# Layernorms batch by batch, and a grouped attention loop turned per score bank, in an eight-layer kernel on Trainium2

## The chip, the cores and the metric

The kernel runs on the 8 cores of one Trainium2 chip. Each core computes 2 of the 16 batches with the same program, and no core waits for another. The metric is the device time of the slowest core, in microseconds (us). TensorE (PE) multiplies and transposes, VectorE (DVE) and ScalarE (ACT) do elementwise work and read PSUM, GpSimd (POOL) helps, and SyncE (SP) issues DMAs. PSUM has 8 banks of 512 float32 columns. Engines meet through semaphores only: each runs its own list of instructions in order, and an instruction that waits holds all that is listed behind it on its engine.

## The reference

Eight residual layers, alternating attention and feed-forward, each on a layernorm of the running sum `x` (16 batches, 100 tokens, 256 wide). The context has 1444 tokens per batch.

```python
def _layernorm(x, axis=-1, eps=1e-05):
    m = jnp.mean(x, axis=axis, keepdims=True)
    v = jnp.var(x, axis=axis, keepdims=True)
    return (x - m) / jnp.sqrt(v + eps)

x = x + _L0_xattn_ref(_layernorm(x, axis=-1), ctx_2048, ...)   # 32 heads of 8
x = x + _L0_ffn_ref(_layernorm(x, axis=-1), ...)               # experts
x = x + _L1_xattn_ref(_layernorm(x, axis=-1), ctx_2048, mask)  # one wide head
x = x + _L1_ffn_ref(_layernorm(x, axis=-1), ...)               # experts
x = x + _L2_xattn_ref(_layernorm(x, axis=-1), ctx_2048, ...)   # grouped attention
x = x + _L2_ffn_ref(_layernorm(x, axis=-1), ...)               # experts
x = x + _L3_xattn_ref(_layernorm(x, axis=-1), ctx_2048, ...)   # one wide head
x = x + _L3_ffn_ref(_layernorm(x, axis=-1), ...)               # quantised layer
```

The grouped attention, with 16 query heads of 128 and 4 key and value heads:

```python
q = rms_norm((x @ Wq).reshape(B, S, 16, 128), q_norm_w)
k = rms_norm((ctx @ Wk).reshape(B, S_enc, 4, 128), k_norm_w)
v = (ctx @ Wv).reshape(B, S_enc, 4, 128)          # k and v repeated for groups of 4 heads
probs = softmax(einsum('bqhd,bkhd->bhqk', q, k) * 128 ** -0.5)
out = einsum('bhqk,bkhd->bqhd', probs, v).reshape(B, S, 2048) @ Wo
```

## The kernel before, in words

The program is a list of stages: `a0` (32 heads), `m0` (experts), `w1` (wide attention), `m1`, `g2` (grouped attention), `m2`, `p3` and `w3` (projections and wide attention), `q3`. A stage has one function per engine, and each engine runs the stages' functions one after the other, so the order of all work is written by hand. The sum of the layers stays in SBUF as `X` (100 tokens by 2 batches by 256).

**Layernorms** (class `Layernorm`). VectorE does `bn_stats` for both batches, then `bn_aggr` for both; ScalarE forms the reciprocal root of both variances with one Ln and one Exp; VectorE normalises batch 0 and batch 1 into `xn`; TensorE transposes both; the result is copied into `XT`, in the expert stages both batches by VectorE. While the chain runs, TensorE multiplies an identity a fixed number of times (`keep_warm`, L130, counts `WARM_LN` and `WARM_TURNED`). An expert stage (`mixture`) ends with one ScalarE copy `yt` of both batches (L1108), transposes into one bank and one addition to `X` (L1190).

**Grouped attention** (`grouped_attention`). Per batch, 16 items (12 key tiles of up to 128 tokens and 4 query groups) are projected, normalised and turned, and 12 value tiles are projected (`project_values`); values are kept as a high and a low float16 part. Then 16 heads follow in steps. In step s TensorE does, in this order: the scores of head s into three banks (`scores`, L1924, 512, 512 and 420 columns, three products each for the high and low parts), the 12 transposes of head s-1's probabilities into three banks of 5, 5 and 2 tiles (`transpose`, L1934), value projections in steps 0 to 2, from step 5 on in odd steps the output of a pair of heads (`output`, L1961), and half of a pair's value products (`values`, L1948, 18 of them). VectorE takes the maximum of each score bank (`maximum`, L2117), then the greatest of the three, and from it the bias of the exponential (L2122); ScalarE forms exp in two instructions (`exps`, L2026, over bank 0 and over banks 1 and 2) with the row sums in accumulators. Turned probabilities are copied by ScalarE as high parts (`probabilities_high`, L2037); VectorE subtracts for the low parts (`probabilities_low`, L2129). Every second step VectorE adds two heads' outputs to `X` (`add`, L2136 to L2146), each divided by its row sum. The last five steps of batch 0 are interleaved with the first five items of batch 1.

The orders of a step on VectorE and ScalarE are:

```python
# VectorE
if s < H2:              maximum(s, b)
if 1 <= s < H2 + 1:     probabilities_low(s - 1, b, range(2))
if 5 <= s < H2 + 5 and s % 2 == 1: add((s - 5) // 2, b)
if 1 <= s < H2 + 1:     probabilities_low(s - 1, b, range(2, NB))
# ScalarE
if 5 <= s < H2 + 5 and s % 2 == 1: outputs_out((s - 5) // 2, b)
if 1 <= s < H2 + 1:     probabilities_high(s - 1, b, range(2))
if s < H2:              exps(s, b)
if 1 <= s < H2 + 1:     probabilities_high(s - 1, b, range(2, NB))
```

## Time and profile before

| | us |
|---|---|
| median of 3 runs | 626.84 (626.42 to 627.55) |
| the profiled execution | 625.34 |
| its span on the slowest core (core 2) | 623.4 |
| spans of the eight cores | 613.0 to 623.4 |
| TensorE busy | 583.9 (94%) |
| VectorE busy | 433.4 (70%) |
| ScalarE busy | 339.2 (54%) |

The page counts an engine as busy while an instruction is in it. Matmuls overlap, and the page models their ends, so the distance from one start to the next tells how long TensorE is taken by a matmul. Grouped attention lasts from about 252 to 516 us of the span: projections of batch 0 to 293.7, its heads to about 377, projections of batch 1 to about 424, its heads to 516. The granted TensorE clock there is 1.00 of full speed (2.4 GHz) in every stretch of these windows.

### The profile page before, as it was taken

The page shows a single profiled execution, that of the slowest core. Times are in us where ns is not written, and L with a number is a line of the kernel's source. Part 1 is how long each engine was busy: PE and PEld are TensorE (multiplying, and loading weights), DVE is VectorE, ACT ScalarE, POOL GpSimd, SP SyncE. Part 2 cuts the span into 40 slices and gives each one's busy share as a digit, 9 for nine tenths or more (in the row PEclk, how much of TensorE's full clock was granted, in tenths as well). Part 3 has the DMA queues.
Part 4 walks back from the last instruction along what each step waited for, and adds up shares of the span by engine and source line. Part 5 has one row for each costly group of instructions (what it writes and reads, how often), then busy time and mean ns, then how long its engine had stood idle before and what let it go on. Part 6 is the DMA issues. An engine that isn't in the chain of part 4 may idle for free.

```text
span 623.4 us, 16756 instructions; the slowest of 8 cores (613.0 to 623.4 us)
## 1 busy us (share of the span) xinstructions
PE 583.9 (94%) x7037; PEld 451.2 (72%) x7037; DVE 433.4 (70%) x1074; ACT 339.2 (54%) x727; POOL 70.5 (11%) x117
## 2 busy tenths in 40 slices
PE   8879999999999999999989999998999998989995
PEld 5447777778996899555577777554677788989774
DVE  6838998755437366698688886997788876345346
ACT  4848888883222232586766665776666653223340
POOL 3212322210320024000000000000000001223000
PEclk9979999999999999999999999999999999999999
DMA  8930000000479325300000000000000000567200
GB/s 230 316 109 3 4 5 4 5 4 2 126 217 325 102 68 196 143 1 1 0 1 2 1 1 1 2 1 0 1 2 2 1 1 2 159 235 219 75 3 15
DMA packets 17605, 40.29 MB, mean 65 GB/s; under 512 B 1938, under 2 KB 12054, under 8 KB 17274
## 3 DMA queue, kind: packets, MB, share of 16 engines
q1 hardware_dynamic: 17530, 39.22, 20.1%
q8 instruction: 56, 0.92, 0.6%
q14 instruction: 19, 0.16, 0.1%
HBM read 39.01 MB, written 0.20 MB: 63 GB/s over the span
## 4 chain that ended last, share of the span: by engine, by line
PE 66%; ACT 14%; DVE 11%; DMA 4%; issue 3%; SPq 1%; DVEq 0%; ACTq 0%
PE psum L1049 11%; ACT g_pr L2026 7%; PE psum L1863 7%; PE psum L1924 6%; PE psum L1056 6%; PE psum L650 5%; PE psum L667 4%; PE psum L1948 4%; PE psum L614 4%; PE psum L1934 3%; DMA h_ctxT<-in_ctxT 2%; PE psum L1882 2%; DVE g_mx L2117 2%; PE psum L1961 2%; PE psum L1909 2%
## 5 line engine op out<-in xcount | busy, mean ns | idle before, releaser
L1049 PE MATMUL psum<-XT,W 128*128 128x200 f32 x448 | 84.9, 335 | 2.5 <-DMA W<-in_L_W 2.5
L739 ACT ACTIVATE a_pr<-psum 128x800 f32<-128x800 f32 (+1 forms) x96 | 76.6, 832 | 19.0 <-PE psum L650 18.1
L1116 POOL TENSOR_TENSOR m_h<-m_hu,m_WB 128x200 f32<-128x200 f32 x56 | 37.7, 677 | 409.9 <-ACT m_WB L1102 360.6
L1049 PEld LDWEIGHTS psum<-XT,W 128*128 128x128 f32 x448 | 75.4, 190 | 2.9 <-DMA W<-in_L_W 2.8
L1924 PE MATMUL psum<-g_KT,g_QT 128*100 128x512 f16 (+1 forms) x288 | 67.9, 369 | 8.8 <-ACT g_pr L2026 8.2
L2037 ACT ACTIVATE g_pt<-psum 128x500 f16<-128x500 f32 (+1 forms) x96 | 44.5, 500 | 49.3 <-PE psum L1934 49.3
L1863 PE MATMUL psum<-g_Wkv,ctx_parts 128*128 128x512 f16 (+1 forms) x288 | 68.4, 379 | 0.0
L2129 DVE TENSOR_TENSOR g_pt<-psum,g_pt 128x500 f16<-128x500 f32 (+1 forms) x96 | 51.5, 565 | 22.8 <-ACT g_pt L2037 22.8
L2026 ACT ACTIVATE g_pr<-psum,g_nb,g_pos 100x512 f32<-100x512 f32 x64 | 60.5, 957 | 11.4 <-DVE g_nb L2122 11.4
L667 PE MATMUL psum<-a_pr,h_vs 128*9 128x100 f32 (+1 forms) x1536 | 58.2, 253 | 6.1 <-issue 6.1
L1924 PEld LDWEIGHTS psum<-g_KT,g_QT 128*100 128x100 f16 x288 | 32.8, 124 | 36.9 <-ACT g_pr L2026 18.8
L1089 ACT ACTIVATE m_th<-psum 128x200 f32<-128x200 f32 x56 | 18.9, 337 | 72.5 <-PE psum L1049 72.5
L650 PE MATMUL psum<-h_qbd,a_kt 128*32 128x400 f16 (+1 forms) x736 | 54.4, 340 | 2.7 <-ACT a_pr L739 2.0
L2117 DVE TENSOR_REDUCE g_mx<-psum 100x1 f32<-100x512 f32 (+1 forms) x96 | 56.9, 646 | 0.0
L1166 DVE SCALAR_TENSOR_TENSOR m_a<-m_th,psum 128x200 f32<-128x200 f32 x56 | 20.2, 361 | 52.7 <-ACT m_th L1089 52.6
L1948 PE MATMUL psum<-g_pt,g_V 128*128 128x200 f16 (+1 forms) x576 | 54.6, 249 | 0.0
L667 PEld LDWEIGHTS psum<-a_pr,h_vs 128*9 128x9 f32 (+1 forms) x1536 | 41.1, 92 | 17.1 <-issue 10.1
L1948 PEld LDWEIGHTS psum<-g_pt,g_V 128*128 128x128 f16 (+1 forms) x576 | 50.1, 98 | 2.6
L1863 PEld LDWEIGHTS psum<-g_Wkv,ctx_parts 128*128 128x128 f16 (+1 forms) x288 | 28.8, 101 | 24.8
L1056 PE MATMUL psum<-m_h,W 128*128 128x200 f32 x224 | 46.3, 335 | 0.0
L1056 PEld LDWEIGHTS psum<-m_h,W 128*128 128x128 f32 x224 | 38.6, 190 | 1.2 <-POOL m_h L1116 1.2
L1934 PE MATMUL psum<-ident,g_pr 100*128 100x100 f32 (+1 forms) x384 | 38.3, 249 | 0.1
(301 smaller groups left out, 948.1 us busy)
## 6 DMA issues: line engine op xcount, KB each, us to landing
W<-in_L_W SPq DMA_DIRECT2D x28, 768.0 KB, 5.5
c_values<-in_ctx SPq DMA_DIRECT2D x4, 1280.0 KB
g_Wq<-in_L_Wq SPq DMA_DIRECT2D x1, 2048.0 KB, 16.3
g_Wo<-in_L_Wo SPq DMA_DIRECT2D x1, 2048.0 KB, 21.0
h_ctxT<-in_ctxT SPq DMA_DIRECT2D x1, 1444.0 KB, 15.5
h_ctxT<-in_ctxT SPq DMA_DIRECT2D x1, 932.0 KB, 10.8
c_values<-in_ctx SPq DMA_DIRECT2D x8, 82.0 KB
h_Wkv<-in_L_WkvT SPq DMA_DIRECT2D x1, 512.0 KB, 7.1
```

Source lines behind the costliest of these rows:

```text
L650: last = nc.tensor.matmul(k.psum[rows, SC + 2 * (r % 2) + g % 2, 0:4 * S], kt[:, n % 2, g, rows], qbd[:, b, g, :, :].rearrange("p h n -> p ...
L667: last = nc.tensor.matmul(k.psum[32 * h:32 * h + HD0 + 1, PV + g // 4, (g % 4) * S:(g % 4 + 1) * S], vs[0:MSZ[t], n % VS, 4 * g + h, :], p ...
L739: nc.scalar.activation(pr[0:m, n % 2, r, :, :], k.psum[0:m, bank:bank + 2, 0:4 * S], ACT.Exp).then_inc(exp_done, 1)
L1049: last = nc.tensor.matmul(k.psum[:, at + c % BUF, 0:T], weights.gate_up(first + c, n, w), k.XT[:, w, :], start=(w == 0), stop=(w == DC - 1))
L1056: last = nc.tensor.matmul(k.psum[:, Y, o * T:(o + 1) * T], weights.down(first + c, o), h[:, c % BUF, :], start=(c == 0 and o == 0), stop=( ...
L1863: last = nc.tensor.matmul(out, k.context.parts[:, b, x, c, MOFF[t]:MOFF[t] + m], gw.Wkv[:, kv, y, c, :], start=(c == 0 and j == 0), stop=( ...
L1924: last = nc.tensor.matmul(k.psum[0:S, SC + g, 0:n], QT[:, q, h, :], KT[:, key, h // GRP, g * BANK:g * BANK + n], start=(j == 0), stop=(j = ...
L1934: last = nc.tensor.transpose(k.psum[0:MSZ[t], TR + g, (t % TB) * S:(t % TB + 1) * S], pr[:, h % 2, MOFF[t]:MOFF[t] + MSZ[t]], k.ident[0:S, ...
L1948: last = nc.tensor.matmul(k.psum[:, OUT, 0:2 * S], V[0:MSZ[t], v, t, g * HD2:(g + 1) * HD2], pt[0:MSZ[t], p % 2, x, t, :, :].rearrange("p ...
L2026: nc.scalar.activation(pr[:, h % 2, at], k.psum[0:S, SC:SC + NS, :].rearrange("p g n -> p (g n)")[:, at], ACT.Exp, scale=gw.pos[0:S, 0:1], ...
L2117: nc.vector.tensor_reduce(mx[:, h % 2, g:g + 1], k.psum[0:S, SC + g, 0:min(BANK, M - g * BANK)], AX.X, ALU.max).then_inc(mx_ready, 1)
L2129: last = nc.vector.tensor_tensor(lo, src, hi, ALU.subtract)
```

## The change

Two things are changed.

**Layernorms.** The tiles of all layernorms but the last are one shared set. Statistics, aggregate, Ln, Exp and normalisation are done for each batch by itself, so ScalarE has four small instructions where it had two. The stage ahead does a part: an expert stage adds batch by batch, in two banks, and does the next layernorm's statistics (`moments`) after each batch; the attention stages call `ahead` in front of their last addition, which does statistics and normalisation of batch 0, and waits for ScalarE in between. In the expert stages ScalarE copies batch 0 into `XT` and VectorE batch 1.

**The loop.** Transposes come in three banks of 4 tiles. Each bank waits for its own part of the exponential, and the three stand at different places of a step: behind the scores of bank 0, behind those of bank 2, and at the step's end. The maximum of the raw scores, the greatest of three and the product for the bias become three `tensor_scalar` instructions, which multiply a bank by the negative scale, write the products to `least`, and carry the smallest in the accumulator from bank to bank (`bias`). The factor 2^12 goes from the exponential's bias into ScalarE's copy and VectorE's subtraction, and the undoing factor of the values into ScalarE's copy of the output. Outputs are multiplied and added one head per step. ScalarE's and VectorE's third part of a head moves to the next step.

The diff, cut to its core:

```diff
+    def moments(self, dve, b, added=None):
+        if b in self.measured:
+            return
...
+        vector.bn_stats(self.stats[:, b, :], self.k.X[:, b, :]).then_inc(self.stats_ready.sem, 1)
+        dve.wait_ge(*self.stats_ready(b + 1))
+        vector.bn_aggr(self.mv[:, b, :], self.stats[:, b, :]).then_inc(self.mv_ready.sem, 1)
+    def normalise(self, dve, b):
...
+        dve.wait_ge(*self.rstd_ready(b + 1))
+        self.k.nc.vector.tensor_scalar(self.xn[:, b, :], self.k.X[:, b, :], self.mv[:, b, 0:1], self.rstd[:, b:b + 1],
+                                       ALU.subtract, ALU.mult).then_inc(self.xn_ready.sem, 1)
+    def ahead(self, dve, added):
+        self.moments(dve, 0, added)
+        self.normalise(dve, 0)
...
     def act(self, act):
-        act.wait_ge(*self.mv_ready(B))
-        scalar.activation(self.lnv[:], self.mv[:, :, 1], ACT.Ln, bias=self.k.eps[0:S, 0:1]).then_inc(self.lnv_ready.sem, 1)
...
+        for b in range(B):
+            act.wait_ge(*self.mv_ready(b + 1))
+            scalar.activation(self.lnv[:, b:b + 1], self.mv[:, b, 1:2], ACT.Ln, bias=self.k.eps[0:S, 0:1]).then_inc(self.lnv_ready.sem, 1)
...
         def step(s):
+            if s - LO == NT - 1:
+                stage.following.ahead(dve, stage.added)
             if s - LO >= 0 and (s - LO) % MT == MT - 1:
                 add(s - LO)
...
-        nc.vector.tensor_tensor(k.X[:], k.psum[0:S, R, :].rearrange("p (b d) -> p b d", b=B), k.X[:], ALU.add).then_inc(x_added.sem, 1)
+        for b in range(B):
+            dve.wait_ge(*y_done(b + 1))
+            nc.vector.tensor_tensor(k.X[:, b, :], k.psum[0:S, YT[b], 0:D], k.X[:, b, :], ALU.add).then_inc(x_added.sem, 1)
+            stage.following.moments(dve, b, stage.added)
...
-    TB = 5
+    TB = BANK // P
...
-    IN_STEP = {0: [7, 8], 1: [9], 2: [10, 11]}
+    IN_STEP = {0: [7, 8], 1: [9, 10], 2: [11]}
+    OUT_STEP = {5 + h: [h] for h in range(H2 - 2)} | {H2 + 3: [H2 - 2, H2 - 1]}
...
         def head_step(s, b):      # TensorE
             if s < H2:
-                scores(s, b)
+                scores(s, 0, b)
             if 1 <= s < H2 + 1:
-                transpose(s - 1, b)
+                transpose(s - 1, 0, b)
+            if s < H2:
+                scores(s, 1, b)
+                scores(s, 2, b)
+            if 1 <= s < H2 + 1:
+                transpose(s - 1, 1, b)
             for t in IN_STEP.get(s, []):
                 project_values(t, b)
-            if 5 <= s < H2 + 5 and s % 2 == 1:
-                output((s - 5) // 2, b)
+            for h in OUT_STEP.get(s, []):
+                output(h, b)
             if 3 <= s < H2 + 3:
                 values((s - 3) // 2, (s - 3) % 2, b)
+            if 1 <= s < H2 + 1:
+                transpose(s - 1, 2, b)
...
+        def bias(h, g, b):
+            n = min(BANK, M - g * BANK)
+            to = nb[:, h % 2:h % 2 + 1] if g == NS - 1 else mx[:, h % 2, g:g + 1]
+            dve.wait_ge(s_done, (b * H2 + h) * NS + g + 1)
+            if g > 0:
+                dve.wait_ge(mx_ready, (b * H2 + h) * (NS - 1) + g)
+            nc.vector.tensor_scalar(least[:, 0:n], k.psum[0:S, SC + g, 0:n], gw.neg[0:S, 0:1],
+                                    mx[:, h % 2, g - 1:g] if g else None, ALU.mult, ALU.min,
+                                    accum_out=to).then_inc(nb_ready if g == NS - 1 else mx_ready, 1)
...
-                    last = nc.vector.tensor_tensor(lo, src, hi, ALU.subtract)
+                    last = nc.vector.scalar_tensor_tensor(lo, src, P_GROW, hi, ALU.mult, ALU.subtract)
...
+                if (h, b) == (H2 - 2, B - 1):
+                    stage.following.ahead(dve, stage.added)
```

How this moves instructions is shown at three places. On TensorE one steady step of grouped attention reads as follows before (`g_pr` are probabilities, `g_pt` the turned ones, `g_ot` the output of a pair):

```order
L1924 MATMUL psum<-g_KT,g_QT 100x512 x6
L1924 MATMUL psum<-g_KT,g_QT 100x420 x3
L1934 MATMUL psum<-ident,g_pr 128x100 x10
L1934 MATMUL psum<-ident,g_pr 82x100 x2
L1961 MATMUL psum<-g_Wo,g_ot 100x256 x2
L1948 MATMUL psum<-g_pt,g_V 128x200 x18
```

and with the change:

```order
L1955 MATMUL psum<-g_KT,g_QT 100x512 x3
L1964 MATMUL psum<-ident,g_pr 128x100 x4
L1955 MATMUL psum<-g_KT,g_QT 100x512 x3
L1955 MATMUL psum<-g_KT,g_QT 100x420 x3
L1964 MATMUL psum<-ident,g_pr 128x100 x4
L1991 MATMUL psum<-g_Wo,g_ot 100x256
L1978 MATMUL psum<-g_pt,g_V 128x200 x18
L1964 MATMUL psum<-ident,g_pr 128x100 x2
L1964 MATMUL psum<-ident,g_pr 82x100 x2
```

The transposes are spread over the step in three groups of four, and each step has one output instead of two in every second. On VectorE a steady step that adds reads as follows before (`g_mx` and `g_nb` are the maxima and the bias):

```order
L2117 TENSOR_REDUCE g_mx<-psum 100x1 x3
L2120 TENSOR_REDUCE g_top<-g_mx 100x1
L2122 TENSOR_SCALAR g_nb<-g_top,g_neg 100x1
L2129 TENSOR_TENSOR g_pt<-psum,g_pt 128x5x100 x2
L2136 TENSOR_REDUCE g_total<-g_part 100x2
L2138 RECIPROCAL g_rs<-g_total 100x2
L2140 TENSOR_SCALAR g_rs<-g_rs,g_undo_v 100x2
L2146 SCALAR_TENSOR_TENSOR X<-psum,g_rs,X 100x256 x2
L2129 TENSOR_TENSOR g_pt<-psum,g_pt 82x2x100
```

and with the change:

```order
L2168 TENSOR_SCALAR g_least,g_mx<-psum,g_neg 100x512
L2168 TENSOR_SCALAR g_least,g_mx<-psum,g_neg,g_mx 100x512
L2168 TENSOR_SCALAR g_least,g_nb<-psum,g_neg,g_mx 100x420
L2176 SCALAR_TENSOR_TENSOR g_pt<-psum,g_pt 128x2x100
L2176 SCALAR_TENSOR_TENSOR g_pt<-psum,g_pt 82x2x100
L2176 SCALAR_TENSOR_TENSOR g_pt<-psum,g_pt 128x4x100 x2
L2187 TENSOR_REDUCE g_total<-g_part 100x2
L2189 RECIPROCAL g_rs<-g_total 100x2
L2194 SCALAR_TENSOR_TENSOR X<-psum,g_rs,X 100x256
```

Five instructions for the bias became three, each with a second output, and the low parts of the third bank now belong to the head before the last and stand first. On VectorE at the turn from `a0` to `m0` (`a_ot` is attention's output, `a_rs` its reciprocal sums), before:

```order
L836 COPY a_ot<-psum 128x400 x2
L844 RECIPROCAL a_rs<-psum 100x16
L846 TENSOR_TENSOR a_on<-psum,a_rs 100x128
L851 TENSOR_TENSOR X<-X,a_on 100x128
L844 RECIPROCAL a_rs<-psum 100x16
L846 TENSOR_TENSOR a_on<-psum,a_rs 100x128
L851 TENSOR_TENSOR X<-X,a_on 100x128
L229 BN_STATS m_ln_stats<-X 100x6 x2
L232 BN_AGGR m_ln_mv<-m_ln_stats 100x2 x2
L237 TENSOR_SCALAR m_ln_xn<-X,m_ln_mv,m_ln_rstd 100x256 x2
```

and with the change:

```order
L853 COPY a_ot<-psum 128x400 x2
L234 BN_STATS ln_stats<-X 100x6
L236 BN_AGGR ln_mv<-ln_stats 100x2
L243 TENSOR_SCALAR ln_xn<-X,ln_mv,ln_rstd 100x256
L861 RECIPROCAL a_rs<-psum 100x16
L863 TENSOR_TENSOR a_on<-psum,a_rs 100x128
L868 TENSOR_TENSOR X<-X,a_on 100x128
L861 RECIPROCAL a_rs<-psum 100x16
L863 TENSOR_TENSOR a_on<-psum,a_rs 100x128
L868 TENSOR_TENSOR X<-X,a_on 100x128
L234 BN_STATS ln_stats<-X 100x6
L236 BN_AGGR ln_mv<-ln_stats 100x2
```

Batch 0's layernorm now stands between the copies and the reciprocal, batch 1's stays behind the addition.

## Rows read from the trace of the kernel before

**Rows 1.** Page, first part: busy us, share of the span, instructions.
```profile
PE 583.9 (94%) x7037; PEld 451.2 (72%) x7037; DVE 433.4 (70%) x1074; ACT 339.2 (54%) x727; POOL 70.5 (11%) x117
```

**Rows 2.** Timeline, TensorE, two steady steps: start us, us, operation, count, [idle before].
```profile
326.18 1.99 PE L1924 MATMUL psum<-g_KT,g_QT 128*100 128x512 f16 x9
328.01 1.19 PE L1934 MATMUL psum<-ident,g_pr 100*128 100x100 f32 x12
329.04 1.71 PE L1948 MATMUL psum<-g_pt,g_V 128*128 128x200 f16 x18
330.59 0.81 PE L1924 MATMUL psum<-g_KT,g_QT 128*100 128x512 f16 x3
331.63 1.38 PE L1924 MATMUL psum<-g_KT,g_QT 128*100 128x512 f16 x6 [0.23 <-ACT g_pr L2026]
...
333.88 1.03 PE L1961 MATMUL psum<-g_Wo,g_ot 128*100 128x256 f32 x4
334.75 1.71 PE L1948 MATMUL psum<-g_pt,g_V 128*128 128x200 f16 x18
336.29 1.99 PE L1924 MATMUL psum<-g_KT,g_QT 128*100 128x512 f16 x9
```

**Rows 3.** Timeline, ScalarE, the first of these steps.
```profile
328.64 1.06 ACT L2037 ACTIVATE g_pt<-psum 128x500 f16<-128x500 f32 x2 [2.07 <-PE psum L1934]
329.59 0.78 ACT L2026 ACTIVATE g_pr<-psum,g_nb,g_pos 100x512 f32<-100x512 f32 x1
330.25 0.21 ACT L2026 ACTIVATION_READ_ACCUMULATOR g_pr<-psum,g_nb,g_pos 100x1 f32 x1
```

**Rows 4.** Timeline, VectorE, the same steps.
```profile
327.13 1.78 DVE L2117 TENSOR_REDUCE g_mx<-psum 100x1 f32<-100x512 f32 x3
328.94 0.15 DVE L2120 TENSOR_REDUCE g_top<-g_mx 100x1 f32<-100x3 f32 x1
329.13 0.21 DVE L2122 TENSOR_SCALAR g_nb<-g_top,g_neg 100x1 f32<-100x1 f32 x1
...
334.23 1.25 DVE L2129 TENSOR_TENSOR g_pt<-psum,g_pt 128x500 f16<-128x500 f32 x2
335.40 0.15 DVE L2136 TENSOR_REDUCE g_total<-g_part 100x2 f32<-100x4 f32 x1
...
336.97 0.35 DVE L2129 TENSOR_TENSOR g_pt<-psum,g_pt 82x200 f16<-82x200 f32 x1
```

**Rows 5.** Groups by line and shape, whole span: count | busy us, mean ns | idle before.
```profile
L2026 ACT ACTIVATION_READ_ACCUMULATOR g_pr<-psum,g_nb,g_pos 100x1 f32 x64 | 13.3, 208 | 0.0
L795 DVE TENSOR_SCALAR a_raw<-psum,cp_undo_kv 128x512 f32<-128x512 f32 x12 | 9.0, 748 | 2.5 <-PE psum L614 2.5
```

**Rows 6.** Timeline, TensorE, the first scores of batch 0.
```profile
293.71 2.03 PE L1924 MATMUL psum<-g_KT,g_QT 128*100 128x512 f16 x9 [0.31 <-DVE g_QT L2105]
```

**Rows 7.** Waits of TensorE, whole span: us in total, times, longest.
```profile
PE psum L1961 <- ACT g_ot L2044: 1.9, 3, 1.0
```

**Rows 8.** Timeline, VectorE, from `a0` to `m0`.
```profile
144.39 1.06 DVE L836 COPY a_ot<-psum 128x400 f32<-128x400 f32 x2 [7.00 <-PE psum L667]
145.70 0.26 DVE L844 RECIPROCAL a_rs<-psum 100x16 f32<-100x16 f32 x1 [0.26 <-PE psum L681]
...
147.35 0.74 DVE L229 BATCH_NORM_STATS2 m_ln_stats<-X 100x6 f32<-100x256 f32 x2
148.01 0.30 DVE L232 BATCH_NORM_AGGREGATE m_ln_mv<-m_ln_stats 100x2 f32<-100x6 f32 x2
148.91 0.73 DVE L237 TENSOR_SCALAR m_ln_xn<-X,m_ln_mv,m_ln_rstd 100x256 f32<-100x256 f32 x2 [0.60 <-ACT m_ln_rstd L245]
```

**Rows 9.** Timeline, TensorE: logits of `m0`; transposes and logits of `m2`.
```profile
150.65 0.84 PE L1022 MATMUL psum<-Wr,XT 128*100 128x8 f32 x8
...
519.52 0.71 PE L251 MATMUL psum<-ident,m_ln_xn 100*128 100x100 f32 x4 [0.37 <-DVE m_ln_xn L237]
...
520.79 0.86 PE L1022 MATMUL psum<-Wr,XT 128*100 128x32 f32 x8
```

261 lines of the change are left out of this document (137 added, 124 removed).

## Prediction

> **What bounds the kernel now.** I read the page's busy shares first: TensorE is busy 94% of the span [rows 1], so only what it waits for can be gained. Then TensorE's timeline inside the grouped attention loop, which shows two steps (two heads) from 326.18 to 336.29, that is 10.11 us [rows 2]. By the distances between starts: nine score products 1.83, twelve transposes 1.03, eighteen value products 1.55, so a step without output is 4.41; the pair of outputs is 334.75 - 333.88 = 0.87. The second step takes 336.29 - 330.59 = 5.70, and 5.70 - 4.41 - 0.87 = 0.42 is waiting: after bank 0's three products (3 x 0.216 = 0.65, so until 331.24) bank 1 starts only at 331.63, on ScalarE's exponentials. Work per step is thus 4.41 + 0.87/2 = 4.84, and the period is 5.055.
>
> The busy figure alone prints only 0.23 of idleness for this wait [rows 2], since the tail of a matmul counts as busy. The Trainium skill ("Trainium Kernel Development and Optimization", Performance Expectations) calls matmul busy time a bad metric, because matmuls are pipelined. By busy time the ten steady steps of a batch could gain 5 x 0.23 = 1.15 us, by starts 2.1; the rows decide for the second.
>
> ScalarE's timeline tells why: both 500-column copies of the previous head stand ahead of the exponentials [rows 3], and they need the transposes, which follow all nine score products. VectorE's timeline [rows 4] shows 2.13 us from the first maximum to the next operation (327.13 to 329.13, and 0.13 more), two low parts in 335.40 - 334.23 = 1.17, and 336.97 - 335.40 = 1.57 for an addition of two heads.
>
> **The change part by part.**
>
> *Steady steps.* I walk one changed step on TensorE from 0. Bank 0 of the scores to 0.65, four transposes of the head before (4 x 0.086 = 0.34) to 0.99, banks 1 and 2 (0.65 + 0.53) to 2.17, four transposes to 2.51, one output (0.43) to 2.94, values to 4.49, four transposes to 4.84: the same work. VectorE can start a bank about 0.25 after its last issue (a matmul's tail of 0.16, as 330.59 + 0.81 stands to 331.24 [rows 2], and a tenth for the signal). The new operation on 512 columns: an operation of this size with one pointer scalar took 0.748 [rows 5]. A second pointer adds about 0.06 (the tiny operation with one pointer took 0.21, the one without 0.15 [rows 4]). Its accumulator is a cost that no VectorE row shows. The nearest rows are ScalarE's accumulator reads: 0.21 us each [rows 5], but the exponential lasts 0.78 from 329.59, and its read ends at 330.25 + 0.21 = 330.46, 0.09 later [rows 3]. I take 0.09, the one measured with the operation it belongs to; nothing is the bound below (the product itself could hardly be quicker than the maximum's 0.6 from start to start, [rows 4]), 0.21 the bound above. Then bank 0's product runs from 0.9 to 1.74; bank 1's from 1.90 (when its scores are there) to 2.79; bank 2's (420 columns, 0.10 shorter) from 2.83 to 3.63. The exponentials start at 3.67. From their start to the score bank that waits for both took 331.63 - 329.59 = 2.04 [rows 2, 3]: 5.71. Bank 1 of the next step is due at 4.84 + 0.99 = 5.83. So the wait of 0.42 per pair goes, with 0.12 to spare. The copies that stood ahead of the exponentials are done by 3.2.
>
> VectorE's own sum per step: three products 2.5 with their links; low parts, now 400, 400, 200 and 200 columns instead of 500, 500 and 200, which cost 0.48, 0.48, 0.27 and 0.27 by the two sizes of before (0.585 for 500; 0.35 less the 0.08 by which neighbours overlap, 334.23 + 1.25 against 335.40, for 200 [rows 4]): 1.5; an addition 0.4 plus half of the two remaining small operations, 0.2. Together 4.6 of 4.84: the cover is thin, and if it went, VectorE would set the period. Changing a subtraction to a multiply-and-subtract, and giving ScalarE's copies a scale, add no instruction; ScalarE has some 3.3 of 4.84 to do. Gain: ten steps per batch, five waits of 0.425, two batches: **4.3**.
>
> *First six steps of a batch.* Scores of head 0 start at 293.71 [rows 6], those of head 6 at 326.18 [rows 2]: 32.5, and the work between (54 score products, 60 transposes, five value projections of 6 x 0.216 = 1.30, three value halves, one pair of outputs) is 28.1: 4.3 of waiting. Walking the new order as above, the stalls left are: about 0.7 where the second of step 1's projections waits for VectorE's low part of tile 8, now behind two products; 0.7 and 0.6 in steps 2 and 3, where the third transposes of a head wait for the previous head's low part, which VectorE does after its products; 0.7 in sum on exponentials. That is 2.7, so 1.6 per batch: **3.2**.
>
> *Turn to the second batch, and the end.* Output waits for ScalarE's copy three times, 1.9 us, 1.0 the longest [rows 7]; the longest is at the turn, where ScalarE now makes that copy right after the first square. With the neighbouring waits I count 1.6 there before and 1.1 after: **+0.5**. At the end of the second batch nothing covers the chain: the third transposes, their copy and the output's copy now stand in a row ahead of output 12, and the transposes of bank 1 wait for the last exponential: 1.4 before, 2.1 after: **-0.7**.
>
> *Layernorms.* Before, the statistics, aggregates and normalisations of both batches run in pairs (0.74, 0.30, 0.73), with 0.60 from the aggregates' end (148.01 + 0.30) to the first normalisation at 148.91 for ScalarE's two operations [rows 8]. For batch 1 alone the chain is shorter by 0.33 + 0.13 + 0.32 = 0.78. It is gained only so far as TensorE stands behind its fixed warming matmuls. After grouped attention, 0.5 ahead of the transposes at 519.52 and 0.25 ahead of the logits at 520.79 [rows 9] can go, since the copies into XT now run on two engines: +0.8. At m1 +0.6, w1 +0.4, p3 +0.2 by the same sum with their smaller gaps. At the entry of grouped attention nothing, since the first key's own norm follows. At m0 the change costs. Its early normalisation stands behind the copies of a_ot (end 145.45) and ahead of the reciprocal at 145.70 [rows 8], and it waits for ScalarE's Ln and Exp. One batch's statistics and aggregate 0.6, ScalarE 0.6, normalisation 0.4: VectorE reaches the reciprocal near 147.05, 1.3 late. Queued behind it are the whole batch 1 addition (145.70 to 147.35) and batch 1's statistics; TensorE's transposes and the logits at 150.65 [rows 9] wait for those. The shorter chain gives 0.8 back: -0.5. Sum **+1.5**.
>
> *Sum.* 4.3 + 3.2 + 0.5 - 0.7 + 1.5 = 8.8. The profiled execution took 625.34 (span 623.4), 1.5 below the median 626.84 of the runs shown; it becomes 616.5, the median **618.0**.
>
> **The rivals.**
> 1. *VectorE binds.* The accumulator read costs its full 0.21. The Trainium skill ("VectorE: DVE Perf Modes", Two Vector instructions with no wait between them) says that an operation which also writes out its accumulator is two instructions; by that, five VectorE instructions per head become six, not three. In rows: 0.12 more three times makes VectorE's 4.6 per step 4.95. The steady gain falls to (5.055 - 4.95) x 20 = 2.1, the early one to 2.0; with +0.5 - 0.7 + 1.5 the gain is 5.4: 621.4. For it: VectorE's thin cover. Against: ScalarE's read hides most of itself [rows 3].
> 2. *Slower.* The product with accumulation runs well below one column per cycle in the loop. Should it take twice the time per column, the maximum's 1444 columns (1.8 us, [rows 4]) gain about 1.5 per step: VectorE needs 6.1 against 5.055, 32 steps lose 34, and the rest gives 1.3: 659. It turns slower than before as soon as one product costs some 0.17 more than I take, for then a step exceeds 5.055 by what the rest gives. Against: the same shapes in other operations run at one column per cycle [rows 4, 5].
> 3. *More.* The early stalls that I leave (2.7 per batch) mostly vanish, since they hang on sums of ten small terms: 3.5 more, 614.5.
> 4. *The layernorms give nothing,* m0's loss outweighing the rest by taking a longer path than I see: 619.5.
>
> **How the numbers follow.** Forecast 0.50, rival 1 0.18, rival 2 0.07, rival 3 0.14, rival 4 0.08, no change 0.03. The range 613.0 to 622.5 takes in rivals 1, 3 and 4 with about a microsecond around; outside are rival 2, no change, and tails. About 0.2% (1.3 us) is what a measurement can tell from no change. Faster by more than that: all but rival 2 and no change, 0.90; same 0.03; slower 0.07.
>
> **What would show it.** Steady steps: starts of head pairs 9.69 apart on TensorE, no wait of score bank 1; VectorE's products near 0.75 and 0.80, reads under 0.2, and its busy share in the loop near 95%. Early: head 6's scores 30.4 after head 0's, third transposes waiting for low parts in steps 2 and 3. End: a wait of about 1.0 ahead of output 12. m0: a VectorE wait for ln_rstd between the a_ot copies and the reciprocal, and the logits about 0.5 later, counted from attention's last value product. Wrong would be a period above 9.8, whose wait then names VectorE's products, or layernorm transposes that still wait at m2.

## The result, and the profile after

The changed kernel takes 620.33 us (the median of 618.88, 620.09, 620.56 and one longer run) against 626.63 for the kernel before in the same session: the ratio is **0.9889, 95% interval [0.9863, 0.9914]**, about 7 us less. In some executions the cores of a die ran at a lower granted clock than the others and took longer; the ratios leave such runs out, an experiment without a ratio has too few others, and the stage times below are those of the other cores. The forecast was 618.0, the range 613.0 to 622.5.

The page of the profiled execution (618.88 us, slowest core 4), its head and its first part:

```profile
span 616.9 us, 17030 instructions; the slowest of 8 cores (608.0 to 616.9 us)
...
PE 584.4 (95%) x7037; PEld 455.2 (74%) x7037; DVE 435.6 (71%) x1122; ACT 351.4 (57%) x779; POOL 70.2 (11%) x117
```

Busy times are almost those of [rows 1]. What changed is how long TensorE waits, and that is read by stage. The table gives stages on TensorE from start to start, medians over the cores of each profile: the loop from the first scores to the last output; m0 from the last value product of `a0` to the first logits; from m0's logits to m1's; m2 from the last output to the logits; and from p3's layernorm transposes to the end. The rest (the stretch to the end of `a0`, and from m2's logits to p3) differs from core to core by 4 us or more in every kernel with the arrival of data, and says nothing here.

| kernel | loop | m0 | m0 to m1 | m2 | p3 to end |
|---|---|---|---|---|---|
| before | 222.4 | 6.56 | 65.35 | 4.69 | 40.7 |
| changed | 214.4 | 7.26 | 64.50, 66.19 on two cores | 4.23 | 41.7 |

So the loop gives 8.0 (the forecast 7.3), the layernorms less than forecast, and two things cost that the forecast does not have: 1.0 in the last stage on all cores, and 1.7 on two of the eight cores behind m0, of which core 4, the slowest, is one.

TensorE's timeline, two steady steps of the changed kernel (start us, us, operation, count), which answers to [rows 2]:

```profile
332.30 0.81 PE L1955 MATMUL psum<-g_KT,g_QT 128*100 128x512 f16 x3
332.95 0.51 PE L1964 MATMUL psum<-ident,g_pr 100*128 100x100 f32 x4
333.30 1.35 PE L1955 MATMUL psum<-g_KT,g_QT 128*100 128x512 f16 x6
334.48 0.51 PE L1964 MATMUL psum<-ident,g_pr 100*128 100x100 f32 x4
334.83 0.60 PE L1991 MATMUL psum<-g_Wo,g_ot 128*100 128x256 f32 x2
335.26 1.71 PE L1978 MATMUL psum<-g_pt,g_V 128*128 128x200 f16 x18
336.81 0.51 PE L1964 MATMUL psum<-ident,g_pr 100*128 100x100 f32 x4
337.15 0.81 PE L1955 MATMUL psum<-g_KT,g_QT 128*100 128x512 f16 x3
```

No row has an idle time, and the period is 337.15 - 332.30 = 4.85, the work that the prediction counted (4.84). VectorE in the first of these steps, which answers to [rows 4] (here also the idle time before a row and what ended it):

```profile
333.17 0.74 DVE L2168 TENSOR_SCALAR_CACHE_REDUCE g_least<-psum,g_neg 100x512 f32<-100x512 f32 x1
333.84 0.08 DVE L2168 DVE_READ_ACCUMULATOR g_least<-psum,g_neg 100x1 f32 x1
334.15 0.81 DVE L2168 TENSOR_SCALAR_CACHE_REDUCE g_least<-psum,g_neg,g_mx 100x512 f32<-100x512 f32 x1 [0.23 <-PE psum L1955]
334.89 0.08 DVE L2168 DVE_READ_ACCUMULATOR g_least<-psum,g_neg,g_mx 100x1 f32 x1
335.09 0.71 DVE L2168 TENSOR_SCALAR_CACHE_REDUCE g_least<-psum,g_neg,g_mx 100x420 f32<-100x420 f32 x1
335.73 0.08 DVE L2168 DVE_READ_ACCUMULATOR g_least<-psum,g_neg,g_mx 100x1 f32 x1
335.73 1.59 DVE L2176 SCALAR_TENSOR_TENSOR g_pt<-psum,g_pt 128x200 f16<-128x200 f32 x4
```

The products take 0.74 and 0.81, as forecast (0.75 and 0.80). The accumulator's read is a row of its own, 0.08 long, but it starts within the product (334.89 is before 334.15 + 0.81) and the low parts start together with the last one (335.73), so it adds almost nothing. The Trainium skill ("VectorE: DVE Perf Modes", Two Vector instructions with no wait between them) says that such an operation is two instructions; the trace agrees, it shows two rows for each.

TensorE's waits over the whole span: engine, what it waits at, for whom, us in total, times, the longest.

```profile
PE psum L271 <- DVE ln_xn L243: 1.8, 4, 0.9
...
PE psum L1991 <- ACT g_ot L2084: 1.7, 3, 1.0
...
PE psum L1964 <- DVE g_pt L2176: 1.5, 4, 0.5
...
PE psum L1897 <- DVE g_V L2158: 0.7, 2, 0.4
```

The kernel before had, ahead of all these, the wait of the score banks for ScalarE:

```profile
PE psum L1924 <- ACT g_pr L2026: 8.2, 20, 1.1
```

It is gone; what is left in the loop is mainly VectorE's low parts in the first steps, and ScalarE's copy of the output at the ends.

### The profile page after: what moved, and what is told of

Read it like the earlier page. It is cut to its first block, busy times and chain, and to the rows that moved or that the text cites. A ratio compares the mean times of both kernels' runs of the same rounds, so it can differ in the third digit from the quotient of the medians.

```text
span 616.9 us, 17030 instructions; the slowest of 8 cores (608.0 to 616.9 us)
## 1 busy us (share of the span) xinstructions
PE 584.4 (95%) x7037; PEld 455.2 (74%) x7037; DVE 435.6 (71%) x1122; ACT 351.4 (57%) x779; POOL 70.2 (11%) x117
## 4 chain that ended last, share of the span: by engine, by line
PE 76%; DVE 11%; ACT 5%; DMA 4%; issue 3%; SPq 0%; DVEq 0%; ACTq 0%
PE psum L1070 12%; PE psum L1955 8%; PE psum L1897 7%; PE psum L1978 7%; PE psum L1077 6%; PE psum L683 5%; PE psum L666 5%; PE psum L1964 4%; PE psum L630 4%; DVE g_least L2168 3%; DMA h_ctxT<-in_ctxT 2%; PE psum L1991 2%; PE psum L1916 2%; PE psum L1943 2%; PE psum L1550 2%
## 5 line engine op out<-in xcount | busy, mean ns | idle before, releaser
L1070 PE MATMUL psum<-XT,W 128*128 128x200 f32 x448 | 87.3, 341 | 3.1 <-DMA W<-in_L_W 3.1
L1070 PEld LDWEIGHTS psum<-XT,W 128*128 128x128 f32 x448 | 77.6, 195 | 3.5 <-DMA W<-in_L_W 3.4
L2077 ACT ACTIVATE g_pt<-psum 128x400 f16<-128x400 f32 (+2 forms) x128 | 48.6, 416 | 29.0 <-PE psum L1964 26.5
L2168 DVE TENSOR_SCALAR_CACHE_REDUCE g_least<-psum,g_neg,g_mx 100x512 f32<-100x512 f32 x64 | 48.7, 762 | 9.9 <-PE psum L1955 5.8
L2176 DVE SCALAR_TENSOR_TENSOR g_pt<-psum,g_pt 128x400 f16<-128x400 f32 (+2 forms) x128 | 51.3, 458 | 1.5 <-ACT g_pt L2077 1.5
L1964 PE MATMUL psum<-ident,g_pr 100*128 100x100 f32 (+1 forms) x384 | 48.8, 250 | 2.0 <-DVE g_pt L2176 1.5
L1964 PEld LDWEIGHTS psum<-ident,g_pr 100*128 100x128 f32 (+1 forms) x384 | 40.6, 137 | 12.4 <-issue 3.8
```

The costliest lines, as they stand in the source:

```text
L1070: last = nc.tensor.matmul(k.psum[:, at + c % BUF, 0:T], weights.gate_up(first + c, n, w), k.XT[:, w, :], start=(w == 0), stop=(w == DC - 1))
L1964: last = nc.tensor.transpose(k.psum[0:MSZ[t], TR + g, (t % TB) * S:(t % TB + 1) * S], pr[:, h % 2, MOFF[t]:MOFF[t] + MSZ[t]], k.ident[0:S, ...
L2168: nc.vector.tensor_scalar(least[:, 0:n], k.psum[0:S, SC + g, 0:n], gw.neg[0:S, 0:1], mx[:, h % 2, g - 1:g] if g else None, ALU.mult, ALU.m ...
L2176: last = nc.vector.scalar_tensor_tensor(lo, src, P_GROW, hi, ALU.mult, ALU.subtract)
```

## The experiments

### Which part of the change does what

**The loop alone**, and **the layernorms alone**. Each kernel is the kernel before with one half of the diff.

> The kernel before with the changed grouped attention loop alone; all layernorms and the other stages as before. Theory: what the loop shows in the trace of the changed kernel is its own doing, so first scores to last output takes 214.4 us instead of 222.4, and the time is 8.0 less than before, 618.6. Rival: the late stall of 0.5 at one value product of the last wide attention, which the changed kernel has on all eight cores and the kernel before on none, comes with the loop's list of TensorE instructions; then that stage keeps its loss of about 0.9 and the time is 619.5.

> The layernorm part of the change alone, with the grouped attention loop of before. Theory: m0 loses 0.7, m1's stretch gains 0.85, m2 0.5, p3 0.3, so 0.9 in sum: 625.7, and the last wide attention as before if its new stall belongs to the loop. Rival: the stall belongs to the layernorm part (its different order on VectorE and ScalarE ahead of the last attention); then the last stage loses 0.9 and the time is 626.6, no change.

| kernel | loop | m0 | m0 to m1 | m2 | p3 to end |
|---|---|---|---|---|---|
| loop alone | 214.4 | 6.57 | 65.35 | 4.75 | 41.4 |
| layernorms alone | 222.4 | 7.26 | 64.50, 66.2 to 66.3 on four cores | 4.34 | 40.7 |

The parts add up by stage. The loop alone measured 0.9919 [0.9882, 0.9956] of the kernel before. The 8.0 is the loop's, and so is the loss in the last stage, although nothing is changed there (the rival of the first expectation, the theory of the second). The layernorms alone (a single run of 627.36, no ratio) gain 0.85 up to m1 and 0.35 at m2, and lose 0.7 at m0 on all cores and 1.7 more on four. By these stages that half gains about 0.5 on four cores and loses about 1.2 on the others, so it does not shorten the slowest core.

**The bias as before.** Three maxima, the greatest, one product, at the places of the three accumulating products:

```diff
-            nc.vector.tensor_scalar(least[:, 0:n], k.psum[0:S, SC + g, 0:n], gw.neg[0:S, 0:1],
-                                    mx[:, h % 2, g - 1:g] if g else None, ALU.mult, ALU.min,
-                                    accum_out=to).then_inc(nb_ready if g == NS - 1 else mx_ready, 1)
+            nc.vector.tensor_reduce(mx[:, h % 2, g:g + 1], k.psum[0:S, SC + g, 0:n], AX.X, ALU.max).then_inc(mx_ready, 1)
+            if g == NS - 1:
...
+                nc.vector.tensor_reduce(top[:, h % 2:h % 2 + 1], mx[:, h % 2, :], AX.X, ALU.max).then_inc(top_ready, 1)
...
```

> The changed kernel with the bias formed as before (three maxima, the greatest, one product; five instructions) at the places of the accumulating products. Theory A, the order of the transposes is what gains: by the rows the three maxima, the greatest and the product need 0.2 less of VectorE per step and end 0.2 later behind the last scores, so the steady period stays at 4.85 (within 0.05) and the time within 1 us of the changed kernel. Theory B, the accumulating products are what gains: the wait of score bank 1 comes back with some 0.2 to 0.4 per pair of steps, and the time is 2 to 5 us longer than the changed kernel's.

The loop takes 213.44 on all eight cores, 0.9 less than with the accumulating products, and the kernel 0.9874 [0.9835, 0.9912] of the one before. VectorE's timeline there, a steady step (core 7):

```profile
333.12 1.19 DVE L2165 TENSOR_REDUCE g_mx<-psum 100x1 f32<-100x512 f32 x2 [0.30 <-PE psum L1955]
334.35 0.16 DVE L2168 TENSOR_REDUCE g_top<-g_mx 100x1 f32<-100x3 f32 x1
334.54 0.21 DVE L2170 TENSOR_SCALAR g_nb<-g_top,g_neg 100x1 f32<-100x1 f32 x1
334.67 1.59 DVE L2176 SCALAR_TENSOR_TENSOR g_pt<-psum,g_pt 128x200 f16<-128x200 f32 x4
```

From bank 1 to the low parts these four operations (two maxima, the greatest, the product) take 334.67 - 333.12 = 1.55, the two accumulating products took 335.73 - 334.15 = 1.58. In steady steps TensorE sets the pace and nothing changes (43.64 for nine steps with either). In steps 1 to 4 of a batch VectorE's chain sets it: from bank 0's operation to the low parts step 2 takes 2.74 instead of 2.85, and the four steps together are 0.42 shorter, in both batches. Theory A holds: fewer instructions gained nothing here, and cost 0.9.

**Undoing the order, and the pairs.** First the transposes go back behind all nine score products, then (in another kernel) the outputs go back to pairs.

```diff
             if s < H2:
                 scores(s, 0, b)
-            if 1 <= s < H2 + 1:
-                transpose(s - 1, 0, b)
-            if s < H2:
                 scores(s, 1, b)
                 scores(s, 2, b)
             if 1 <= s < H2 + 1:
+                transpose(s - 1, 0, b)
                 transpose(s - 1, 1, b)
```

> The changed kernel with one part undone: the first two groups of transposes stand behind all nine score products again (the third stays at the step's end); bias, one output per step and the rest as changed. Theory A, as the prediction has it: the old place of the transposes holds ScalarE's copies in front of the exponentials, so the wait of score bank 1 comes back; by the old trace 0.42 per pair of steps or more, 4 us over the 20 steady steps. Theory B, evenness: before, the wait stood only in the step without an output (4.41 of work, the other 5.28). Counted from a step's start the exponentials then began at 3.41 and freed bank 1 at 5.45; in even steps of 4.84 bank 1 is due at 5.49. So with even steps the old order waits 0.1 per step at most and the loop takes 0 to 2 us more than the 214.4 of the changed kernel, of which the early steps are a part.

```diff
-    OUT_STEP = {5 + h: [h] for h in range(H2 - 2)} | {H2 + 3: [H2 - 2, H2 - 1]}
+    OUT_STEP = {5 + 2 * p: [2 * p, 2 * p + 1] for p in range(PAIRS)}
...
```

> The changed kernel with the other part undone: outputs and additions in pairs in every second step again; the transposes between the scores as changed. Theory A, order alone gains: steady pairs stay at 9.70, the loop within 0.5 us of 214.4. Theory B, evenness: in the changed trace ScalarE has freed score bank 1 about 0.26 before TensorE comes to it; a step without output is 0.43 shorter, so some 0.17 of waiting comes back per pair of steps, 1.7 us over the ten pairs of both batches, and the loop takes about 216.

With the order undone the loop takes 224.9, more than before the change, and both theories missed the place. TensorE's wait there, and the row in the timelines of TensorE and of ScalarE:

```profile
PE psum L1991 <- ACT g_ot L2082: 9.6, 15, 1.0
```

```profile
341.84 0.68 PE L1991 MATMUL psum<-g_Wo,g_ot 128*100 128x256 f32 x2 [0.63 <-ACT g_ot L2082]
```

```profile
340.96 0.50 ACT L2075 ACTIVATE g_pt<-psum 128x400 f16<-128x400 f32 x1 [1.44 <-PE psum L1964]
341.36 0.42 ACT L2082 ACTIVATE g_ot<-psum,g_undo_v 128x200 f32<-128x200 f32 x1
```

(all of core 3) In the steady steps the score banks wait for nobody, as the evenness theory had it. But on ScalarE the copy of the output (L2082) stands behind the first copy of turned probabilities, which waits for the transposes that TensorE does just ahead of the output. So TensorE waits for a copy that waits for TensorE.

With the pairs undone the loop takes 216.2, 1.85 more, near theory B's 1.7, though not by the wait that it named (core 3):

```profile
338.90 1.71 PE L1978 MATMUL psum<-g_pt,g_V 128*128 128x200 f16 x18
340.65 0.53 PE L1964 MATMUL psum<-ident,g_pr 100*128 100x100 f32 x4
```

From start to start 1.75 stand where eighteen value products take 1.55: the third transposes come 0.2 late in every second step. VectorE's low part of the third bank, which they need, stands at 339.87 there, pushed back by a double addition:

```profile
336.42 1.08 DVE L2192 SCALAR_TENSOR_TENSOR X<-psum,g_rs,X 100x256 f32<-100x256 f32 x2
...
339.87 1.59 DVE L2174 SCALAR_TENSOR_TENSOR g_pt<-psum,g_pt 128x200 f16<-128x200 f32 x4
```

**The old place with the output's copy first.** The kernel with the order undone, and on ScalarE:

```diff
+            if 5 <= s < H2 + 5 and s % 2 == 1:
+                outputs_out((s - 5) // 2, b)
             if 1 <= s < H2 + 1:
-                probabilities_high(s - 1, b, [0])
-            if 5 <= s < H2 + 5 and s % 2 == 1:
-                outputs_out((s - 5) // 2, b)
-            if 1 <= s < H2 + 1:
-                probabilities_high(s - 1, b, [1])
+                probabilities_high(s - 1, b, [0, 1])
```

> The changed kernel with the first two groups of transposes behind all nine score products, as in the run with the order undone, but with ScalarE's copy of the output ahead of its copies of the turned banks. Theory: the 10.5 us that the undone order lost were TensorE waiting for that copy, which stood behind a copy that waits for the transposes just ahead of the output; with the copy first the loop takes 214.4 to 216. Rival: the old place itself costs (score bank 1 waits for the exponentials, 0.2 or more per step); then the loop takes 218 or more.

The loop takes 214.8: of the 10.5 all but 0.45 was that one copy. What is left is in TensorE's waits, and stands in steps 1, 3 and 4 of each batch:

```profile
PE psum L1955 <- ACT g_pr L2064: 1.3, 6, 0.3
```

In a steady step all nine score products stand in one row again, with no wait, and the period is 4.85 (core 3):

```profile
332.58 2.00 PE L1955 MATMUL psum<-g_KT,g_QT 128*100 128x512 f16 x9
337.43 2.00 PE L1955 MATMUL psum<-g_KT,g_QT 128*100 128x512 f16 x9
```

So with even steps the transposes could have stayed where they were. Then **both undone at once**, this kernel with the pairs' edit:

> The changed kernel with both parts undone at once: outputs and additions in pairs in every second step, and the first two groups of transposes behind all nine score products, with ScalarE's copy of the output ahead of the turned banks, as it stood in the kernel before. Alone, the pairs cost 1.85 (loop 216.2 against 214.4) and the old place with the copy first 0.45 (214.8); neither explains the 8.0 that the loop gained. Theory A, the two cover for each other: a step without output is 0.43 shorter and the old place frees score bank 1 later, so the wait of bank 1 comes back at 0.4 or more per pair and the loop takes 219 or more. Theory B, the gain lies in what both leave alone (the third bank's copies and low parts in the next step, each bank's own wait on its exponential, three banks of four): then the costs add up and the loop takes about 216.7.

The loop takes 218.4 (218.41 to 218.44 on four cores), 1.8 more than by the sum of the two (214.4 + 1.85 + 0.45 = 216.7) and a little under theory A's 219, and the wait of before is back in TensorE's timeline (core 4):

```profile
330.24 0.81 PE L1955 MATMUL psum<-g_KT,g_QT 128*100 128x512 f16 x3
331.24 1.38 PE L1955 MATMUL psum<-g_KT,g_QT 128*100 128x512 f16 x6 [0.19 <-ACT g_pr L2062]
```

From start to start bank 1 stands 1.00 behind bank 0, where 0.65 of work is, in every second step, and steps 6 to 15 take 44.97 (before 44.85). Theory A holds for the steady steps: bank 1 waits there only where both are undone. But the two parts are not worth the same. From step 6 to step 15 of a batch:

| | transposes in the new order | at the old place, copy first |
|---|---|---|
| one output per step | 43.64 | 43.64 |
| outputs in pairs | 44.53 | 44.97 |

Even steps alone bring the whole steady gain. The new order alone brings 0.44 of 1.33: with pairs the wait of bank 1 goes, but the third transposes then wait for VectorE, as shown above. Theory B holds for the rest: from the first scores to step 6 this kernel takes 30.71, before it was 32.47, with the whole change 29.94. So most of the early gain lies in what both leave alone: the third bank's move into the next step, the waits by bank, the banks of four, the moved value tile. Which of these it is was not taken apart; the accumulating products cost there (0.42 a batch).

**A dose for VectorE.** One operation more behind the first and the second product of a head:

```diff
...
+            if g < NS - 1:
+                nc.vector.tensor_scalar(junk[:, g:g + 1], gw.neg[0:S, 0:1], 1.0, None, ALU.mult)
```

> The changed kernel with one more operation of one column on VectorE behind the first and behind the second product of each head, about 0.2 us each, their results unused: 0.4 per step, about the price that the first rival gave the accumulator's reads. By the prediction's sum (4.6 of 4.84) VectorE would need 5.0 and the steady period would grow by 0.15, 3 us over 20 steps, and 1 or 2 us more in the early steps. By the rows of the changed kernel VectorE is idle 0.38 per step (0.23, 0.29 and 0.24 in two steps): the period stays within 0.05 of 4.85 and only the early steps lose, 1 to 2 us.

The loop takes 214.8, 0.45 more: 0.16 in the first six steps of each batch, 0.12 in steps 6 to 15 of the first batch and nothing there in the second, so the period stays within 0.02 of 4.85. VectorE in a steady step (core 2):

```profile
333.41 0.15 DVE L2172 TENSOR_SCALAR g_junk<-g_neg 100x1 f32<-100x1 f32 x1
333.73 0.81 DVE L2168 TENSOR_SCALAR_CACHE_REDUCE g_least<-psum,g_neg,g_mx 100x512 f32<-100x512 f32 x1 [0.17 <-PE psum L1955]
334.46 0.08 DVE L2168 DVE_READ_ACCUMULATOR g_least<-psum,g_neg,g_mx 100x1 f32 x1
334.46 0.15 DVE L2172 TENSOR_SCALAR g_junk<-g_neg 100x1 f32<-100x1 f32 x1
334.67 0.71 DVE L2168 TENSOR_SCALAR_CACHE_REDUCE g_least<-psum,g_neg,g_mx 100x420 f32<-100x420 f32 x1
```

Each operation takes 0.15 but uses up little. The first lies in the wait for bank 1's scores (0.17 of idleness is left of 0.23), the second in the link between two products: these stand 334.67 - 333.73 = 0.94 apart, as without it (335.09 - 334.15). So the dose was 0.3, not 0.4, and it took only 0.06 of the idle time of such a step. What it shows is that a small operation in a link between two products is nearly free, although the prediction's sum had counted the links as VectorE's need. How much the cover of 0.38 bears, it does not show.

### What cost: m0

**Statistics ahead, normalisation not.** One line less:

```diff
     def ahead(self, dve, added):
         self.moments(dve, 0, added)
-        self.normalise(dve, 0)
```

> The changed kernel with one line less: ahead does statistics and aggregate of batch 0 and leaves the normalisation to its old place, so VectorE no longer waits for ScalarE in front of attention's last addition. Theory (the wait of 0.60 and the normalisation of 0.41 held up the whole second addition): the m0 logits come 1.0 earlier counted from attention's last value product (6.25 instead of 7.26), m2's 0.2 earlier, w1 and m1 within 0.3; 1.0 to 1.2 faster than the changed kernel. Rival (the loss at m0 hangs on the warming matmuls or on the copies of a_ot): m0 gains under 0.3.

The changed kernel at m0, VectorE and TensorE, which answers to [rows 8, 9]:

```profile
143.31 0.18 DVE L236 BATCH_NORM_AGGREGATE ln_mv<-ln_stats 100x2 f32<-100x6 f32 x1
144.09 0.41 DVE L243 TENSOR_SCALAR ln_xn<-X,ln_mv,ln_rstd 100x256 f32<-100x256 f32 x1 [0.60 <-ACT ln_rstd L265]
144.41 0.25 DVE L861 RECIPROCAL a_rs<-psum 100x16 f32<-100x16 f32 x1
...
147.41 0.41 DVE L243 TENSOR_SCALAR ln_xn<-X,ln_mv,ln_rstd 100x256 f32<-100x256 f32 x1 [0.60 <-ACT ln_rstd L265]
```

```profile
146.60 0.34 PE L271 MATMUL psum<-ident,ln_xn 100*128 100x100 f32 x2
147.88 0.39 PE L271 MATMUL psum<-ident,ln_xn 100*128 100x100 f32 x2 [0.94 <-DVE ln_xn L243]
```

VectorE stands 0.60 for ScalarE ahead of the reciprocal, as forecast, and again at batch 1. In the kernel with one line less, on VectorE (core 6):

```profile
147.70 0.38 DVE L243 TENSOR_SCALAR ln_xn<-X,ln_mv,ln_rstd 100x256 f32<-100x256 f32 x1
148.39 0.41 DVE L243 TENSOR_SCALAR ln_xn<-X,ln_mv,ln_rstd 100x256 f32<-100x256 f32 x1 [0.30 <-ACT ln_rstd L264]
```

Batch 0's normalisation now stands where VectorE would wait for batch 1's root. m0 takes 6.19 instead of 7.26: 1.07 less, as the theory had it, and 0.37 less than before the change. m2 stays at 4.23; the 0.2 expected there did not come. The kernel takes 0.9867 [0.9833, 0.9901] of the one before.

It also removes the 1.7 us that two cores of the changed kernel lose. The granted clock there in the same stretch behind m0's logits, which start at 148.82 on core 4 and at 145.15 on core 7 (stretch, us, busy us of the engines, PEclk, DMA share, GB/s):

```profile
150.20:153.40 3.20, 3.20 (x11) 3.20 (x10) 2.79 (x17) 0.55 (x2) 0.00 (x0) 0.50 0.00 0
```

```profile
146.53:149.73 3.20, 3.20 (x21) 3.20 (x20) 2.79 (x17) 0.89 (x3) 0.00 (x0) 1.00 0.00 0
```

On core 4 the clock is 0.50 (1.2 GHz) and TensorE does 11 matmuls where core 7 does 21 at 1.00 (2.4 GHz). Ahead of it TensorE had done its warming matmuls and then stood 0.94 between the two batches' transposes. One such stretch, beginning 0.7 to 1.5 behind the first logits, is in 29 of the 80 core records of the ten kernels that normalise ahead, and in none of the 32 of the other four (before, the loop alone, this one, and the last one below). It costs 66.19 - 64.50 = 1.7, and the slowest core is often one that it falls on. That normalising ahead brings it is shown by this count; that it is the 0.94 that does, and not something else in the new order, is argued.

### What cost: the last stage

TensorE's timeline of the changed kernel in `w3`, value products of about 21 ns each from start to start:

```profile
590.50 3.46 PE L1546 MATMUL psum<-w_pt,c_values 128*32 128x100 f32 x149
594.20 0.53 PE L1546 MATMUL psum<-w_pt,c_values 128*32 128x100 f32 x11 [0.24 <-issue]
```

"issue" is a wait for nothing that the profile shows. It is 0.49 from start to start, and another of 0.35 stands 255 matmuls later, ahead of the one at 602.90. The two are all but 0.2 to 0.3 of what the stage loses on a core. They stand at the same two places of the list in all ten kernels whose list has the new loop's waits, the first in 75 of 80 core records, the second in 37, and in none of the 32 of the other four (before, the layernorms alone, and the two shorter lists below). Between the places lie 510 matmuls and weight loads and two waits: 512 instructions. The page has this row among the DMA queues (packets, MB, share):

```profile
q8 instruction: 56, 0.92, 0.6%
```

56 packets of 16,384 bytes. TensorE's list has 7037 matmuls, as many weight loads and 332 waits, 14,406 in all: 257 to a packet, so the queue is read here as TensorE's. On core 4 packets start at 591.48 and 600.23, end 1.3 and 1.4 later, and the two stalls end 1.4 and 1.3 behind those ends (one packet between them, at 595.33, ends ahead of other work, without such a stall). So a list that is eaten faster than packets come would stall where a packet ends. The new loop has 80 waits more than the old, and moves these ends by 80.

**A shorter list.** Some waits of the new loop repeat what TensorE has waited for already: a group of transposes for the exponential that the score products ahead of it needed, and the second output of a pair for the pair's copy.

```diff
-            pe.wait_ge(e_ready, (b * H2 + h) * NE + min(g, NE - 1) + 1)
+            if h == H2 - 1 and g < NE:
+                pe.wait_ge(e_ready, (b * H2 + h) * NE + g + 1)
...
-            pe.wait_ge(ot_ready, b * PAIRS + p + 1)
+            if n == 0:
+                pe.wait_ge(ot_ready, b * PAIRS + p + 1)
```

> The changed kernel with TensorE's list made shorter by 103 instructions: waits of the transposes on exponentials, and of every second output on its copy, that the score products or the output ahead of them have waited for already. No work changes. Theory: TensorE's list arrives in packets of 16384 bytes, and the stalls in the last attention stand at one place of the list and 512 instructions behind it, on every core and in each kernel with the new loop (80 instructions longer than before), in none with the old loop; a packet is asked for when the one ahead begins, and takes about 3.1 us, while 256 instructions of its value products take 2.75. Shifted by 103 the packet ends fall behind other work, the stalls at the value products vanish on all cores, and from the last layernorm's transposes to the end it takes 40.7 instead of 41.7 us; the loop is unchanged. Rival (the stalls come from what the changed stages leave behind in the engines, not from the list's length): the last stage stays at 41.4 to 41.9.

The last stage takes 40.59 to 40.74 on the eight cores, against 41.40 to 41.94, and the loop 214.3, unchanged. All 160 products stand in one row again:

```profile
588.93 3.64 PE L1546 MATMUL psum<-w_pt,c_values 128*32 128x100 f32 x160
```

The stalls went with nothing changed but 103 waits fewer in a list, the last of them 80 us earlier. That the length of the list decides is shown; that TensorE waits for the packet is argued from the times above.

### What could be mended

**The first steps and the end of the loop.**

```diff
-    IN_STEP = {0: [7, 8], 1: [9, 10], 2: [11]}
+    IN_STEP = {0: [7, 8], 1: [9], 2: [10], 3: [11]}
...
+            if s == H2 + 1:
+                outputs_out((s - 5) // 2, b)
             if 2 <= s < H2 + 2:
                 probabilities_high(s - 2, b, [2])
...
```

(and VectorE takes the first value tile's low part early only in steps 1 and 3, in the others behind the third bank's low parts)

> The changed kernel with three places of the loop mended: value tiles 9, 10, 11 are projected in steps 1, 2, 3 (one each) instead of two in step 1 and one in step 2; VectorE takes a value tile's low part behind the third bank's low parts in step 2; and ScalarE copies the output of pair 6 ahead of the last head's third bank. Theory (the waits of 0.53, 0.66, 0.42 and 0.13 per batch are VectorE's order, and the 1.1 ahead of output 12 is ScalarE's): step 0 to step 5 takes 23.7 instead of 25.05, in both batches, and the end 0.7 less, so the loop takes 211 instead of 214.4. Rival: steps 1 and 2, with one projection each, become bound by the chain from scores over bias and exponential to the next scores (about 4.5 by the rows of step 0); if that chain takes 4.9, nothing is gained in the early steps, and the loop takes 213.7.

The loop takes 215.8, 1.4 more. The end gave its part: from step 15 of batch 1 to the last output 14.12 instead of 14.90, 0.8 as expected, and the turn 0.44. Step 1 fell from 6.17 to 4.80, but nearly all of that is the projection of 1.30 that moved to step 3 (5.79 instead of 4.95), and step 4 takes 6.61 instead of 4.62 (core 3):

```profile
313.05 1.72 PE L1978 MATMUL psum<-g_pt,g_V 128*128 128x200 f16 x18 [2.02 <-DVE g_V L2160]
```

The value products of step 4 need tile 11, and its low part, which came behind the third bank's, is 2 us late. Neither the theory nor its rival saw that: moving a tile moves who needs it.

**All together.** The bias as before, statistics alone ahead, the shorter list, the output's copy ahead of the last head's third bank, and value tiles 9 in step 1, 10 and 11 in step 2, with their low parts early in steps 1 to 3.

> What the runs so far point to, together: the changed kernel with the bias formed by three maxima as before; statistics alone, without the normalisation, taken ahead of attention's last addition; the redundant waits of TensorE's list left out; value tiles 9 in step 1, 10 and 11 in step 2, their low parts before the second bank's bias in steps 1 to 3; and the output copy of pair 6 ahead of the last head's third bank. By stage against the changed kernel: loop 214.4 less 0.9 (bias), 1.5 (early steps, 0.75 a batch), 0.8 (end) and 0.4 (turn), so 210.8; m0 1.05 less; last stage 0.9 less; the 1.7 that a half clock costs behind m0 on some cores gone. Sum 5.5 to 7 less than the changed kernel: 613.5 to 615. Rival: the early steps are bound by the chain of bias and exponentials as soon as one of them is short, and give back what they gain; the loop then takes 212.3 and the time is 616.

It takes 614.1 (median; 612.69 to 615.75), **0.9815 [0.9783, 0.9846]** of the kernel before, where the change by itself has 0.9889 [0.9863, 0.9914]. By stage: loop 211.0 (expected 210.8), m0 6.20, m0 to m1 64.50 on six cores and 64.6 and 64.7 on two, p3 to end 40.7, and no half clock behind m0. It is faster than both kernels.

## Why the prediction held, and which of its steps did not

The forecast, 8.8 less and 618.0, is 2.3 us below the median of 620.33, and the range holds it. That is in part luck: its errors have both signs (the loop gave 0.7 more, the layernorms 0.6 less), and two losses that it does not have, of 1.0 and 1.7, still fit into the range. By its terms:

- **Steady steps, 4.3.** Ten steps took 10 x 5.055 = 50.55 and take 48.49, so 2.06 a batch and **4.1** in both. The size held, because it was read off the wait itself, whatever removes it; so did the price of a product with its accumulator (from bank 1's start to bank 2's 0.93 forecast, 0.94 measured). **The reason failed.** The step "ScalarE's timeline tells why" put the wait on copies that stand ahead of the exponentials because the transposes follow all nine score products. With the transposes at that old place and the output's copy first, the steady steps lose nothing (43.64 both) and the loop 0.45. The wait stood in the shorter of two uneven steps: one output per step removes it alone, which the prediction's walk has in it but does not name as a reason, and the new order alone brings a third of the gain.
- **VectorE's sum, 4.6 of 4.84.** 8.62 of 9.70 us in two steps are busy, 4.31 a step by busy time (89%, forecast near 95%), about 4.47 with the links (4.85 less the 0.38 of printed idleness). Rival 1 did not come, as the accumulator's read takes 0.08 and not 0.21. Had it come (0.12 more per product), the sum would be 4.83 of 4.85; that it would not have bound is not shown, as the dose took only 0.06 of the cover.
- **First six steps, 3.2.** Head 6 starts 29.94 behind head 0 (forecast 30.4; before 32.47). Of 2.53 a batch 0.43 is one output put off, so the waits give 2.1 a batch, **4.2**. The mis-sized term is the stalls left: forecast 2.7, measured 2.3 (29.94 less the work, 28.1 - 0.43 = 27.67), of which 1.74 are four waits (0.53, 0.66, 0.42, 0.13). These stand where it said, at step 1's second projection and at the third transposes behind the low parts; the rest is spread over delays of about 0.1, and a wait of 0.7 on exponentials did not come.
- **Turn and end, +0.5 and -0.7.** From step 15 to the next batch's scores 53.23 became 52.32, from step 15 to the last output 14.52 became 14.90. Step 15 itself is 0.85 of that each time (5.70 against 4.85), and the put-off output adds 0.43 of work, so the waits give 0.91 - 0.85 + 0.43 = **+0.5** and -0.38 - 0.85 + 0.43 = **-0.8**. The wait of 1.0 ahead of output 12 is there.
- **Layernorms, +1.5.** m0 **-0.7** (forecast -0.5, by the mechanism forecast, a wait for `ln_rstd` between the copies and the reciprocal), w1 and m1 **+0.85** (1.0), m2 **+0.46** (0.8; 0.22 and 0.25 of waiting are left at its transposes and logits), p3 about **+0.3** (0.2; by TensorE's waits for `yt` and for p3's `xn`, 0.6 and 0.4 before, 0.4 and 0.3 now). Sum 0.9. What the prediction missed at m0 is the half clock that can follow the new wait there, 1.7 on the cores where it falls.
- **What was not in the sum:** the last stage's 1.0. The prediction asked of each edit which engine waits; it did not ask what 80 more waits do to the list behind them.

So 8.0 + 0.9 - 1.0 = 7.9 by stages on a core without the half clock, 6.2 on one with it; measured about 7 by the ratio, 6.3 by the medians. Rival 2 (products at half rate) is refuted by the rows at 0.74 and 0.81. Rival 3 (the early stalls mostly vanish) came in small part: 2.3 of the 2.7 stayed. Rival 4 (the layernorms give nothing) is what a core with the half clock shows, where 0.9 less 1.7 is a loss, though not by the longer path that it named.
